# Two decoder layers on eight cores: half 1's expert sum split between VectorE and ScalarE, its tree masks on GpSimd, and a new order of work

## What was changed

- `MOE_ACT = (0, 4)`: for half 1, VectorE adds up experts 0 to 3. ScalarE multiplies experts 4 to 7 by their gates (`moe_scale`), TensorE adds them up with the identity in a PSUM bank (`moe_sum`), and VectorE adds the bank once (`moe_add`). For half 0 nothing of this changes.
- `PICK_FROM = (CH, 0)`: for half 1, GpSimd's products do the selection of all three trees. Its eight `tree_mask` matmuls are gone, and the copies from DRAM bring three trees' ones and zeros (one store, six loads) instead of two trees'.
- `WARM` 8 to 7. `fill` calls around the first products: five to one after the first transposition, one less before `attn0_mix(0)`, two more before `attn0_kv(0)`. In the expert stage of half 1: three and seventeen to six. One less ahead of `ssm_in(0)`, two new ones ahead of half 0's second tree step.
- A new order of calls on all four engines.

```diff
-WARM = 8
+WARM = 7
+MOE_ACT = (0, 4)
+PICK_FROM = (CH, 0)
...
+            def moe_sum(h, b):
+                n = MOE_ACT[h]
+                for i in range(n):
+                    m = MM(cols(P[h][moe_at(h)], b), ident, scaled[h][b * n + i], start=(i == 0), stop=(i == n - 1))
+                    if i % 4 == 0:
+                        m._wait_ge(moe_ready, 2 + b * n + i + 4)
+                m.then_inc(moe_out_ps[h], 1)
...
+            def moe_scale(h, b):
+                n = MOE_ACT[h]
+                if b == 0:
+                    act.wait_ge(dve_step[h], gates_at[h])
+                for i in range(n):
+                    part4, k = divmod(E - n + i, 4)
+                    e = A(scaled[h][b * n + i], cols(P[h][((2, 3), (0, 1))[part4][b]], k), ACT.Copy, scale=gates[h][:, b, E - n + i:E - n + i + 1])
+                    if k == 0:
+                        e._wait_ge(moe_out_ps[h], part4 * G + b + 2)
+                    e.then_inc(moe_ready, 1)
...
+            def moe_add(h):
+                own(h)
+                if MOE_ACT[h] < E:
+                    dve.wait_ge(moe_acc[h], G * (E - MOE_ACT[h]))
+                step(h, V.tensor_tensor(ln_r[h][:], P[h][moe_at(h)][:, 0:T], (ln_r if MOE_ACT[h] < E else x2)[h][:], ALU.add)._wait_ge(moe_out_ps[h], 1 + 2 * G + G))
...
             def tree_hidden(h, k):
-                m = MM(P[h][k % 2][:, 0:T], fw1[:, f, c, :], xT[h][:], start=True, stop=f > 0)
+                m = MM(P[h][k % 2][:, 0:T], fw1[:, f, c, :], xT[h][:], start=True, stop=k >= PICK_FROM[h])
             def tree_leaves(h, k):
-                ready, count = ((hid_act, hid_dve)[k % 2][h], k // 2 + 1) if f == 0 else (hid_picked[h], k - CH + 1)
+                ready, count = ((hid_act, hid_dve)[k % 2][h], k // 2 + 1) if k < PICK_FROM[h] else (hid_picked[h], k - PICK_FROM[h] + 1)
             def tree_pick(h, k):
-                    pool.wait_ge((picked_in, picked_last)[f - 1][h], 32)
-                x = hid[h][k % 4]
-                Q.tensor_tensor(x, x, picked[h][:, (k - CH) * T:(k - CH + 1) * T], ALU.mult)._wait_ge(...)
+                    pool.wait_ge(first_in if f == 0 else (picked_in, picked_last)[f - 1][h], 32)
+                x, ones = hid[h][k % 4], picked_first if f == 0 else picked[h][:, (f - 1) * CH * T:f * CH * T]
+                Q.tensor_tensor(x, x, ones[:, c * T:(c + 1) * T], ALU.mult)._wait_ge(...)
...
             # TensorE, front
-            warm_up(); turn(0, 0); fill(0, 1, 0); fill(0, 1, 0); fill(0, 1, 0); fill(0, 1, 0); fill(0, 1, 0); attn0_qkv(0)
-            turn(1, 0); fill(0, 0, 0); attn0_qkv(1); attn0_kv(0); fill(0, 1, 0); attn0_mix(0); ctx_hk(0); ctx_hv(0)
+            warm_up(); turn(0, 0); fill(0, 1, 0); attn0_qkv(0); turn(1, 0); fill(0, 0, 0); attn0_qkv(1); fill(0, 0, 0); fill(0, 0, 0)
+            attn0_kv(0); attn0_mix(0); ctx_hk(0); ctx_hv(0); ctx_ak(0); attn0_out(0); attn0_kv(1); ctx_av(0)
...
             # TensorE, experts of half 1
-            moe_logits(1); moe_experts(1, 0); moe_experts(1, 1); fill(0, 0, 0); fill(0, 0, 0); fill(0, 0, 0)
-            ssm_gather(0, 1); moe_experts(1, 2); moe_experts(1, 3); ssm_turn(0); fill(0, 1, 0); fill(0, 1, 0)
-            fill(0, 1, 0); fill(0, 1, 0); fill(0, 1, 0); fill(0, 1, 0); fill(0, 1, 0); fill(0, 1, 0); fill(0, 1, 0)
-            fill(0, 1, 0); fill(0, 1, 0); fill(0, 1, 0); fill(0, 1, 0); fill(0, 1, 0); fill(0, 1, 0); fill(0, 1, 0)
-            fill(0, 1, 0); turn(0, 4); turn(1, 3); att_scores(0, 0); ssm_in(1); att_turn(0, 0); fill(0, 0, 0)
+            moe_logits(1); moe_experts(1, 0); moe_experts(1, 1); moe_experts(1, 2); moe_experts(1, 3)
+            ssm_gather(0, 1); moe_sum(1, 0); ssm_turn(0); moe_sum(1, 1); fill(0, 1, 0); fill(0, 1, 0)
+            fill(0, 1, 0); fill(0, 1, 0); fill(0, 1, 0); fill(0, 1, 0); turn(0, 4); turn(1, 3); att_scores(0, 0)
...
             # VectorE, experts of half 1
-            moe_gate_sum(1); ssm_hc(0, 7); moe_both(1); moe_gate_inv(1); moe_gates(1); moe_combine(1, 0)
-            moe_combine(1, 1); ssm_y(0); moe_combine(1, 2); moe_combine(1, 3); moe_combine(1, 4); ssm_sum(0)
-            moe_combine(1, 5); moe_combine(1, 6); ln_stats(0, 3); moe_combine(1, 7); ln_aggr(0); ln_stats(1, 2)
+            ssm_scan(0, 7); moe_one_hot(1); moe_gate_sum(1); moe_both(1); moe_gate_inv(1); moe_gates(1)
+            ssm_hc(0, 7); moe_combine(1, 0); moe_combine(1, 1); moe_combine(1, 2); ssm_y(0); moe_combine(1, 3)
+            ssm_sum(0); ln_stats(0, 3); moe_add(1); ln_aggr(0); ln_stats(1, 2); ln_aggr(1); normalize(0, 3)
...
             # TensorE, where half 1's trees begin
-            turn(1, 5); tree_leaves(0, 18); tree_hidden(0, 21); tree_nodes(1); tree_hidden(1, 1); tree_hidden(1, 0)
-            tree_mask(1, 0); tree_hidden(0, 22); tree_mask(1, 1); tree_sel(1); tree_hidden(1, 2); tree_mask(1, 2)
-            tree_leaves(0, 19); tree_leaves(1, 0); att_scores(0, 1); tree_hidden(1, 4); tree_hidden(1, 3)
+            tree_leaves(0, 12); turn(1, 5); tree_hidden(0, 14); tree_hidden(0, 15); tree_nodes(1)
+            tree_hidden(1, 0); tree_hidden(1, 1); tree_sel(1); tree_hidden(1, 2); tree_hidden(0, 16)
+            tree_hidden(0, 17); tree_leaves(0, 13); tree_leaves(0, 14); tree_leaves(0, 15); tree_hidden(0, 18)
```

More of the change, by code:

```diff
@@ L169, in decoder @@
         hid = [[f[:, (12 + i) * T:(13 + i) * T] for i in range(4)] for f in four]
+        scaled = [[cols(hs[h][i // 4], i % 4) for i in range(G * MOE_ACT[h])] for h in range(HALVES)]
         akT, mk, av = halves("akT", [D, T]), halves("mk", [D, T]), halves("av", [128, T])
@@ L177, in decoder @@
         picked = [p.bitcast(BF16) for p in pt_room]
-        leaves_out = [nc.dram_tensor(f"leaves_out{h}", (2, 2, CH, T), BF16).ap() for h in range(HALVES)]
+        picked_first = four[1][:, 0:4 * T].bitcast(BF16)
+        leaves_out = [nc.dram_tensor(f"leaves_out{h}", (2, 3 - PICK_FROM[h] // CH, CH, T), BF16).ap() for h in range(HALVES)]
         node_bits, selT = halves("node_bits", [128, T], BF16), halves("selT", [128, 3, T], BF16)
@@ L223, in decoder, with moe_at @@
         TD_BITS, TD_VALUES = 1, 2
+        def moe_at(h):
+            return 2 if MOE_ACT[h] > 4 else 0
+        gates_at = [0] * HALVES
         block = ctx.enter_context(nc.Block())
@@ L252, in repeat_leaves @@
             def repeat_leaves(h):
-                sp.dma_start(leaves_out[h].rearrange("two f c t -> c two f t"), selT[h][0:LEAVES, 1:3, :])._wait_ge(sel_T[h], 2).then_inc(leaves_stored[h], 16)
-                for f in (1, 2):
+                lo = PICK_FROM[h] // CH
+                sp.dma_start(leaves_out[h].rearrange("two f c t -> c two f t"), selT[h][0:LEAVES, lo:3, :])._wait_ge(sel_T[h], 2).then_inc(leaves_stored, 16)
+                for f in range(lo, 3):
                     for two in range(2):
[L256 to L260, removed]
+                        rows = leaves_out[h][two, f - lo].rearrange("c t -> (c t)").unsqueeze(0).to_broadcast([LW, CH * T])
+                        to = picked_first if f == 0 else picked[h][:, (f - 1) * CH * T:f * CH * T]
+                        part = sp.dma_start(to[two * LW:(two + 1) * LW, :], rows)
+                        if f == lo and two == 0:
+                            part._wait_ge(leaves_stored, 16 * (h + 1))
+                        part.then_inc(first_in if f == 0 else (picked_in, picked_last)[f - 1][h], 16)
             repeat_leaves(0); repeat_leaves(1)
@@ L595, in _ @@
[L595 to L604, removed]
@@ L630, in _ @@
[L630 to L634, removed]
@@ L635, in _ @@
-            tree_hidden(1, 20); tree_leaves(1, 17); tree_leaves(1, 18); tree_hidden(1, 21); att_turn(0, 1)
-            tree_leaves(0, 23); tree_hidden(1, 22); tree_hidden(1, 23); att_scores(1, 1); tree_leaves(1, 19)
-            tree_leaves(1, 20); tree_leaves(1, 21); tree_leaves(1, 22); att_out(0, 1); tree_leaves(1, 23)
-            att_turn(1, 1); fill(0, 0, 0); att_out(1, 1)
+            warm_up(); turn(0, 0); fill(0, 1, 0); attn0_qkv(0); turn(1, 0); fill(0, 0, 0); attn0_qkv(1); fill(0, 0, 0); fill(0, 0, 0)
@@ new lines, in _ @@
+            attn0_kv(0); attn0_mix(0); ctx_hk(0); ctx_hv(0); ctx_ak(0); attn0_out(0); attn0_kv(1); ctx_av(0)
+            attn0_mix(1); ctx_hk(1); ctx_mk(0); attn0_out(1); turn(0, 1); ctx_hv(1); ctx_ak(1); heads_q(0)
+            ctx_av(1); fold_expert(0, 0); scores(0, 0); fold_expert(0, 1); fold_expert(0, 2); scores(0, 1)
+            scores_turn(0, 0); scores(0, 2); ctx_mk(1); scores(0, 3); scores_turn(0, 1); fold_expert(0, 3)
+            scores_turn(0, 2); turn(1, 1); scores(0, 4); scores_turn(0, 3); heads_q(1); scores(0, 5)
@@ new lines, in _ @@
+            scores_turn(0, 4); values(0, 0); scores(0, 6); scores(0, 7); scores_turn(0, 5); fold_expert(1, 0)
+            scores_turn(0, 6); fold_expert(1, 1); scores_turn(0, 7); scores(1, 0); values(0, 1); scores(1, 1)
+            scores_turn(1, 0); mlp_in(0); scores(1, 2); scores_turn(1, 1); scores(1, 3); mlp_out(0); scores(1, 4)
```

(113 more changed lines are left out.)

61 lines of the change are left out of this document (5 added, 56 removed).

## What the kernel has to compute

```python
x = _layernorm(x + L0_attn(x))        # rotary attention without a softmax
x = _layernorm(x + L0_xattn(x, ctx))  # 16 heads, softmax, then an MLP
x = _layernorm(x + L0_ffn(x))         # mixture of experts
x = _layernorm(x + L1_attn(x))        # selective scan with 16 states
x = _layernorm(x + L1_xattn(x, ctx))  # one head of cross attention
x = _layernorm(x + L1_ffn(x))         # three trees q, k, v, then attention

# mixture of experts: 8 experts, the gates of the best two are not zero
for e in range(E):
    y = y + gates[:, e:e + 1] * ((xt @ w_in[e].T) @ w_out[e].T)

# one tree: 4 levels pick one of 16 leaves, each a layer of 64 hidden units
sel = one_hot(leaf, 16)
hidden = relu(einsum('nd,ldh->lnh', xf, w1) + b1) * sel.T[:, :, None]
out = einsum('lnh,lho->no', hidden, w2) + sel @ b2
```

## The kernel as it stood

| | |
|---|---|
| time, median of 3 runs | 164.0 us (163.98 to 164.15) |
| profiled execution, its own time | 163.72 us |
| its span, slowest core (all cores) | 162.2 us (161.2 to 162.2) |
| granted TensorE clock, mean of each core | 0.989 to 0.995 |
| busy: TensorE | 153.3 us, 95% |
| busy: VectorE | 106.1 us, 65% |
| busy: ScalarE | 65.1 us, 40% |
| busy: GpSimd | 53.0 us, 33% |
| chain that ended last | TensorE 80%, VectorE 13%, ScalarE 3%, issue 2% |

### Its profile

How to read it: one execution, slowest core, us unless ns; L and a number is a source line. 1 busy time by engine, 2 the same in 40 slices (tenths; PEclk the granted TensorE clock), 3 DMA queues, 4 the chain that set the end, 5 groups by cost and what they waited for, 6 DMA issues and landing times.

```text
span 162.2 us, 3040 instructions; the slowest of 8 cores (161.2 to 162.2 us)
## 1 busy us (share of the span) xinstructions
PE 153.3 (95%) x1100; PEld 119.5 (74%) x1100; DVE 106.1 (65%) x276; ACT 65.1 (40%) x167; POOL 53.0 (33%) x74
## 2 busy tenths in 40 slices
PE   6989999999999999999999999999999999999970
PEld 6948976667876566788658778776888888888960
DVE  0098569659879898579999569886726322431374
ACT  3003723616126286755400576631443342324331
POOL 7303640000004000076710103871475401576710
PEclk9999999999999999999999999999999999999997
DMA  2999999970000000000000000045000005400002
GB/s 47 230 320 316 339 342 343 333 289 8 4 0 0 0 4 0 0 4 2 0 0 4 0 0 0 4 131 133 0 0 2 0 8 163 98 0 0 4 0 65
DMA packets 3775, 12.95 MB, mean 80 GB/s; under 512 B 400, under 2 KB 2000, under 8 KB 3120
## 3 DMA queue, kind: packets, MB, share of 16 engines
q1 hardware_dynamic: 3760, 12.75, 25.5%
HBM read 12.45 MB, written 0.29 MB: 79 GB/s over the span
## 4 chain that ended last, share of the span: by engine, by line
PE 80%; DVE 13%; ACT 3%; issue 2%; DVEq 0%
PE bank L556 13%; PE bank L576 9%; PE bank L366 8%; PE bank L472 7%; PE bank L392 5%; PE bank L584 4%; PE bank L420 4%; PE bank L379 4%; DVE ln_r L832 2%; PE bank L277 2%; PE bank L449 2%; DVE experts L863 2%; PE bank L290 2%; PE bank L533 1%; PE bank L493 1%
## 5 line engine op out<-in xcount | busy, mean ns | idle before, releaser
L1170 POOL TENSOR_TENSOR experts<-experts,pt 128x256 f32<-128x256 f32 x32 | 21.0, 669 | 22.0 <-ACT experts L1091 13.2
L1183 POOL TENSOR_TENSOR experts<-experts,pt 128x512 f32<-128x512 f32 x14 | 17.6, 1267 | 30.6 <-DVE experts L863 30.5
L556 PE MATMUL bank<-xT,trees 128*128 128x256 f32 x96 | 26.4, 381 | 0.0
L902 DVE TENSOR_SCALAR experts<-bank,pack_scan 128x256 f32<-128x256 f32 x24 | 11.4, 482 | 17.5 <-PE bank L556 7.0
L1091 ACT ACTIVATE experts<-bank,pack_scan 128x256 f32<-128x256 f32 x24 | 11.4, 476 | 27.0 <-PE bank L556 12.9
L863 DVE TENSOR_TENSOR_SCAN experts<-experts,bank 128x512 f32<-128x512 f32 x16 | 18.9, 1206 | 1.3 <-PE bank L493 0.8
L556 PEld LDWEIGHTS bank<-xT,trees 128*128 128x128 f32 x96 | 16.5, 190 | 3.0 <-issue 0.4
L576 PE MATMUL bank<-experts,trees 128*128 128x256 f32 x64 | 17.0, 380 | 0.0
L366 PE MATMUL bank<-kblk,qrow 128*128 128x512 f32 x32 | 16.5, 603 | 0.0
L472 PE MATMUL bank<-pt,adecs 128*128 128x256 f32 x64 | 16.3, 384 | 0.2 <-DVE pt L846 0.2
L769 DVE TENSOR_REDUCE mx<-bank 128x4 f32<-128x512 f32 x16 | 11.0, 686 | 5.4 <-PE bank L366 5.3
(11 more groups left out here) (182 smaller groups left out, 274.4 us busy)
## 6 DMA issues: line engine op xcount, KB each, us to landing
experts<-in_experts SPq DMA_DIRECT2D x2, 2048.0 KB, 16.4
trees<-in_trees SPq DMA_DIRECT2D x1, 3072.0 KB, 29.9
...
```

What stands on the lines that cost most here:

```text
L556: m = MM(P[h][k % 2][:, 0:T], fw1[:, f, c, :], xT[h][:], start=True, stop=f > 0)
L902: V.tensor_scalar(hid[h][k % 4], P[h][k % 2][:, 0:T], fb1[:, k:k + 1], 0.0, ALU.add, ALU.max)._wait_ge(hid_ps[h], k + 1).then_inc(hid_dve[ ...
L1170: Q.tensor_tensor(x, x, picked[h][:, (k - CH) * T:(k - CH + 1) * T], ALU.mult)._wait_ge((hid_act, hid_dve)[k % 2][h], k // 2 + 1).then_inc ...
L1183: Q.tensor_tensor(by_seq(hs[h][u % STATES], T), by_seq(hs[h][u % STATES], T), bc[h][:, T:2 * T].unsqueeze(1).to_broadcast([128, 2, T]), AL ...
```

## Forecast, written ahead of the run

A chain running through TensorE almost everywhere (80%, VectorE 13%) was taken to set the kernel's end. 164.0 - 1.0 (front) - 1.5 (expert stage) - 0.6 (trees) = 160.9 us, range 159.0 to 163.3.

## On the chip

The edit cost 1.1% of the run time.

The kernel became slower: 165.8 us (median of 4 runs, 165.45 to 166.37) against 164.0 us, a ratio of 1.0113 with a 95% interval of 1.0087 to 1.0138. All times compared here leave out two slow executions of 188.7 and 188.5 us, one of the kernel before and one of a changed kernel, in which cores of one die show a granted clock down to 0.82. The profiled execution took 165.87 us; the span of its slowest core, 5, is 164.3 us where it was 162.2 us.

What follows compares the result with a forecast made beforehand.

Steps and rivals of the forecast that it cites:

- the front: Around the first QKV product: one fill and one warm-up multiply less let it start at about 6.2, 1.0 us off.
- the expert stage: Half 1's expert sum on VectorE: eight of sixteen steps go (2.2 us), one addition comes (at most 0.5), 1.5 us off.
- the trees: Half 1's trees: eight mask matmuls go (0.9 to 2.2 us), two fills come (0.5), 0.6 us off.
- the new order: The order of calls in the changed kernel: counted as nothing.
- The masks themselves: Half 1's eight mask matmuls leave TensorE, 0.9 to 2.2 us; GpSimd, with 5.4 us more products, should keep up.
- the wait for the copies: Half 1's trees at the end: waits for mask copies or GpSimd cost 4 us, for 165 us; slower given 0.12.
- a small correction: At the front: some of the earlier start is lost to matmuls at the lower clock, so 1.0 us was taken.

## Looking back

### Why the forecast of a gain was wrong

The forecast was 160.9 us: 1.0 us off at the front, 1.5 in the expert stage, 0.6 in the trees, nothing for the new order. Measured were 165.8 us against 164.0.

**The main cause is the new order of the tree part.** The prediction counted the new order as nothing; that is the step that failed. With that order alone behind half 0's fifth transposition, all masks on TensorE, the kernel took 167.2 us, 3.1 us more than before. The work is the same but for two fills (0.4 us); TensorE waits more. With the whole tree part alone, order and GpSimd's masks, it took 166.3 us, 2.3 us more than before, which is more than the whole loss of 1.8 us. The order brings half 1's scan and cross attention forward: from half 0's fifth transposition to half 1's sixth it takes 33.7 us in the kernel after for 36.5 before, but 4.9 us of matmuls have moved out of that stretch, behind it, where half 1's own trees already give TensorE enough to do. The waits in it grow from 3.4 to 5.6 us, and behind it they were only 0.7 us before, so there is next to nothing to win back there. TensorE's timeline before, from half 1's scores (L509, L512) over the transposition of the exponentials (L522) to the output (L533), on core 3:

```profile
119.44 0.39 PE L512 MATMUL bank<-mk,xT 128*128 128x128 f32 x2
119.66 0.60 PE L576 MATMUL bank<-experts,trees 128*128 128x256 f32 x2
120.09 0.59 PE L556 MATMUL bank<-xT,trees 128*128 128x256 f32 x2
120.52 0.59 PE L576 MATMUL bank<-experts,trees 128*128 128x256 f32 x2
120.95 1.03 PE L556 MATMUL bank<-xT,trees 128*128 128x256 f32 x4
121.95 0.44 PE L522 MATMUL bank<-pack_attn_in,attn_room 128*128 128x128 f32 x2
122.23 0.60 PE L576 MATMUL bank<-experts,trees 128*128 128x256 f32 x2
122.66 0.59 PE L556 MATMUL bank<-xT,trees 128*128 128x256 f32 x2
123.09 0.61 PE L533 MATMUL bank<-av,attn_room 128*128 128x128 f32 x4
```

and after, on core 0 (L530, L540 and L551 are the same operations):

```profile
116.44 0.39 PE L530 MATMUL bank<-mk,xT 128*128 128x128 f32 x2
116.66 0.60 PE L574 MATMUL bank<-xT,trees 128*128 128x256 f32 x2
117.10 0.59 PE L594 MATMUL bank<-experts,trees 128*128 128x256 f32 x2
117.53 0.27 PE L593 MATMUL bank<-selT,b2parts 128*128 128x256 bf16 x1
117.64 0.60 PE L594 MATMUL bank<-experts,trees 128*128 128x256 f32 x2
118.19 0.44 PE L540 MATMUL bank<-pack_attn_in,attn_room 128*128 128x128 f32 x2
118.46 0.60 PE L574 MATMUL bank<-xT,trees 128*128 128x256 f32 x2
119.10 0.71 PE L551 MATMUL bank<-av,attn_room 128*128 128x128 f32 x4
```

Behind the scores TensorE has five tree matmuls before and three and a short one after; behind the transposition it has two before and one after. The chain gets through sooner: from the last scores to the transposition it takes 1.8 us for 2.5. But TensorE waits 0.2 us ahead of the output, where before it did not wait. No row of busy time shows such waits, since matmul records overlap; the distances from start to start do. Single waits are 0.1 to 0.3 us long and there are more of them: from half 1's fifth transposition to its sixth they add up to about 1.2 us for 0.4, and over half 1's scan ahead of it to about 3.2 us for 2.1. That the waits grow is measured; that too little independent work between the links makes them grow is read from these rows, as no run put the cover back at one link.

One swap of the order stands on VectorE, at half 0's normalization ahead of its trees. Before (core 3) the first scan steps of half 1 come behind it, after (core 5) one of them comes ahead of it:

```profile
97.96 0.73 DVE L708 TENSOR_SCALAR x<-bank,ln_mv,ln_rs 128x128 f32<-128x128 f32 x2
98.61 2.32 DVE L863 TENSOR_TENSOR_SCAN experts<-experts,bank 128x512 f32<-128x512 f32 x2
```

```profile
98.42 1.22 DVE L884 TENSOR_TENSOR_SCAN experts<-experts,bank 128x512 f32<-128x512 f32 x1
99.55 0.70 DVE L722 TENSOR_SCALAR x<-bank,ln_mv,ln_rs 128x128 f32<-128x128 f32 x2
```

That stage is 1.2 us longer (9.5 for 8.3), but TensorE's waits in it grow by only 0.3 us; the rest is matmuls that the order has placed there. What the swap alone costs was not run.

**The masks themselves did what was forecast.** Forecast were 0.9 to 2.2 us less for TensorE, with GpSimd keeping up. Beside the same order with TensorE's masks, GpSimd's masks took the tree stretch of half 1 from 35.3 to 34.1 us and the time from 167.2 to 166.3 us; GpSimd's eight new products waited 0.9 us there, 0.5 us of it for the copies, and as much in the kernel after, none of it for the copies. But they want an order in which the leaves are known well before half 1's trees use them. With GpSimd's masks in the order of before, TensorE stood still for 8.2 us and the kernel took 173.7 us. The prediction weighed the masks and the order as two separate things, and here they are tied: it saw the wait for the copies as a risk, not that an order which avoids it has a price. That run's copies show where the wait comes from. The first load waits until the store has landed and was issued 2.1 us behind it (131.29 to 133.40), and the loaded values were usable at 138.78. The Trainium skill, in "DMA: Bandwidth & Descriptors" under "Anatomy of one DMA — SWDGE (gpsimd) path", puts the fixed part of a transfer issued by GpSimd at about 2.0 us. This store is issued by SyncE, and its 2.1 us come close to that figure.

**The front went the wrong way.** Forecast was 1.0 us less, as fills looked like dead time ahead of a product that could start 1.2 us earlier. With the front alone changed the kernel took 165.06 us against 164.09, 1.0 us more. The first QKV product does start earlier, at 5.7 to 7.0 us on the eight cores of the kernel after and at 6.2 to 7.4 us before. But three cores of eight, there and in the kernel after, run the first two QKV products in 2.90 to 2.93 us instead of 1.46, and the slowest core is the time. The prediction read one core, saw a fill at 0.37 us and a later one at 0.23, and still took the change of speed for a small correction. In 47 of the 48 cores profiled with all fills the two products took 1.46 to 1.53 us, so there the fills had carried TensorE past the slow speed; on one, whose first transposition started last (6.01 us), they took 2.29 us even so. The granted clock is recorded as 1.00 in this stretch (here the kernel after, core 5, from 6 to 11 us; the 1.00 is the clock):

```profile
6.00:11.00 5.00, 4.91 (x13) 3.00 (x13) 1.58 (x3) 0.77 (x2) 0.00 (x0) 1.00 1.02 272
```

So the speed is read from durations: two transposing matmul instructions take 0.66 us where they take 0.38 to 0.41 later, and in the kernel with the long wait the like doubling goes with a granted clock of 0.50. The Trainium skill, in "TensorE: Matmul & The Clock Gate" under "What's actually happening", says that TensorE's clock is throttled by default and that activity releases it; the durations fit that. With the front of before put back into the kernel after, the slowest span fell from about 164.1 to 163.6 us, but the time only from 165.8 to 165.5 us, within its scatter, so the front's share of this kernel's loss is known less well than the front's cost alone.

**The expert stage was right.** Forecast were 1.5 us less. The stage fell from 11.67 to 10.23 us, and with this part alone the kernel took 163.1 us against 164.1, with the slowest span some 1.6 us shorter in four of five runs. ScalarE and the identity matmuls were through just ahead of the addition, so the addition waited for nothing long.

**The sum.** Along the slowest core: front +1.1 us, first transpositions to the expert stage +0.7, expert stage -1.4, everything behind it +1.8; in all +2.1 us of span, and 1.8 us of time. The +0.7 us ahead of the expert stage come with the new order there, too, which also has one fill less; TensorE's waits grow by 0.7 us. It was not run alone.
